# Two graph layers on 5000 nodes: layer 1 in units of 125 adjacency rows over all columns

**Profiler page.** The page is one execution under the profiler, slowest core; times in us unless marked ns, Lnnn a source line. Parts: engine busy times, 40 slices in busy tenths (PEclk is TensorE's granted clock), DMA queues, the critical chain, the costliest instruction groups (busy, mean ns, idle before and its releaser), DMA issues.

```text
span 765.0 us, 17705 instructions
## 1 busy us (share of the span) xinstructions
PE 660.3 (86%) x6527; PEld 574.8 (75%) x6527; DVE 622.5 (81%) x1339; ACT 560.5 (73%) x738; POOL 124.3 (16%) x167
## 2 busy tenths in 40 slices
PE   0385899999999999992577999999999999999992
PEld 0274789889889889881456788888888888888882
DVE  7584676777766767766799999999999999999982
ACT  1285577777777777673687989797979797988882
POOL 3543332332233323100221000000000000000000
PEclk9999899999999999995799999999999999999997
DMA  9799999999999999702001230303041000000000
GB/s 183 71 95 143 153 143 156 210 162 163 207 115 114 115 97 102 71 2 55 15 1 61 89 132 16 148 0 147 0 159 43 13 0 13 2 13 5 8 11 16
DMA packets 52790, 62.15 MB, mean 81 GB/s; under 512 B 10839, under 2 KB 51337, under 8 KB 51462
## 3 DMA queue, kind: packets, MB, share of 16 engines
q0 software_dynamic: 27920, 25.10, 36.3%
q1 hardware_dynamic: 23856, 35.99, 13.8%
q10 hardware_dynamic: 966, 0.42, 0.2%
HBM read 121.14 MB, written 15.41 MB: 178 GB/s over the span
## 4 chain that ended last, share of the span: by engine, by line
PE 72%; DVE 11%; issue 5%; ACT 5%; DMA 4%; POOL 2%; DVEq 0%; ACTq 0%; POOLq 0%
PE ps L527 41%; PE ps L453 19%; PE ps L438 10%; DVE arena L965 4%; ACT mask L612 2%; DMA class_code<-mask 2%; DVE arena L796 2%; DVE arena L926 1%; PE ps L470 1%; DMA arena<-in_L_gnn_h_dram 1%; DVE stage L814 1%; ACT arena L681 1%; PE ps L463 1%; ACT arena L575 1%; DVE xs L830 1%
## 5 line engine op out<-in xcount | busy, mean ns | idle before, releaser
L527 PE MATMUL ps<-arena 128*128 128x258 f16 x3200 | 362.3, 274 | 27.2 <-DVE arena L978 10.8
L527 PEld LDWEIGHTS ps<-arena 128*128 128x128 bf16 x3200 | 309.4, 97 | 80.1 <-issue 14.8
L965 DVE SCALAR_TENSOR_TENSOR arena<-arena,mask 128x500 bf16<-128x500 f32 x400 | 282.2, 746 | 0.2
L612 ACT ACTIVATE mask<-ps 128x1000 fp8e5<-128x1000 f32 x200 | 199.5, 1002 | 78.1 <-PE ps L438 78.0
L453 PE MATMUL ps<-arena 128*128 128x257 f16 x1600 | 213.5, 276 | 20.1 <-DVE stage L814 12.2
L671 ACT ACTIVATE arena<-arena 128x1000 bf16<-128x1000 bf16 x200 | 198.6, 1037 | 35.2 <-PE ps L527 18.0
L926 DVE TENSOR_SCALAR arena<-mask 128x1000 bf16 (+1 forms) x200 | 144.2, 721 | 81.4 <-ACT mask L612 76.8
L453 PEld LDWEIGHTS ps<-arena 128*128 128x128 bf16 x1600 | 148.0, 98 | 44.3 <-DVE stage L814 14.7
L438 PE MATMUL ps<-arena 128*128 128x125 bf16 x1600 | 126.0, 221 | 16.1 <-DMA arena<-class_code 15.8
L438 PEld LDWEIGHTS ps<-arena 128*128 128x128 fp8e5 x1600 | 108.6, 99 | 22.8 <-issue 15.9
L327 POOL DMA_DIRECT2D arena<-in_adj_dram x100 | 77.3, 777 | 137.8 <-PE ps L438 133.8
(11 more groups left out here) (115 smaller groups left out, 261.7 us busy)
## 6 DMA issues: line engine op xcount, KB each, us to landing
arena<-in_adj_dram POOLq DMA_DIRECT2D x50, 437.5 KB, 12.5
mask_spill<-mask SPq DMA_DIRECT2D x5, 2500.0 KB, 12.8
mask<-mask_spill SPq DMA_DIRECT2D x5, 2500.0 KB, 9.0
xs<-in_x_dram SPq DMA_DIRECT2D x10, 256.0 KB, 7.1
arena<-in_L_gnn_h_dram SPq DMA_DIRECT2D x10, 256.0 KB, 10.0
arena<-in_adj_dram POOLq DMA_DIRECT2D x50, 50.8 KB, 13.6
arena<-f_row SPq DMA_DIRECT2D x10, 248.0 KB, 6.2
out_dram<-xs SPq DMA_DIRECT2D x10, 248.0 KB
```

What stands on the lines that cost most here:

```text
L527: last = nc.tensor.matmul(acc_b[:, t, m, :], src[:, p % 4, j, t * ST:t * ST + P], xm[:, k, m].rearrange("p h c -> p (h c)"), start=(k == 0 ...
L612: nc.scalar.activation(mask[:, dsn(g % HALF, 1), 2 * s:2 * s + 2, :].rearrange("p s k c -> p (s k) c"), sets[set_of("pair", s, first)][:, ...
L965: last = nc.vector.scalar_tensor_tensor(vbuf[:, p % 4, j, :], f1b[:, dsn(q % HALF * GW, GW)], nf2[:, k:k + 1], m, ALU.is_gt, ALU.add)
```

**Old kernel.**

| what | value |
|---|---|
| median of 3 runs | 764.85 us (764.13 to 766.06) |
| the profiled execution's own time | 767.05 us |
| its span in the profile | 765.0 us |
| mean granted TensorE clock | 0.97 |
| PE busy | 660.3 us (86%) |
| DVE busy | 622.5 us (81%) |
| ACT busy | 560.5 us (73%) |
| POOL busy | 124.3 us (16%) |
| packets of the adjacency's queue (q0) | 27920, 36.3% of 16 engines' span |

**Reference program.**

```python
def _L0_gnn_ref(input, A, h0, y):
    adj = A * (y @ y.T)
    row_l1 = jnp.maximum(jnp.sum(jnp.abs(adj), axis=1, keepdims=True), EPS)
    adj = adj / row_l1
    return (1.0 - AL) * (adj @ input) + AL * h0          # AL = 0.1

def _L1_gnn_ref(inputs, adj, cmt_weight, W, a1, a2):
    Wh = inputs @ W
    e = jax.nn.leaky_relu(Wh @ a1 + (Wh @ a2).T, negative_slope=0.2)
    scores = jnp.where(adj > 0, e, NEG_INF)
    return jax.nn.relu(jax.nn.softmax(scores, axis=-1) @ Wh)

h = jnp.maximum(_layernorm(x), 0.0)
x = x + _L0_gnn_ref(h, adj, L0_gnn_h0, L0_gnn_y)
h = jnp.maximum(_layernorm(x), 0.0)
return x + _L1_gnn_ref(h, adj, ...)
```

**Change tried.** Layer 1 works in units of 125 adjacency rows over all 5000 columns. A step fills and adds eight column tiles of one unit, so that a unit is five steps and a group of 500 rows twenty, as before. Units 0 and 1 are interleaved; from unit 2 on they follow each other. One accumulator bank is open for each unit, two are used in turn, and the six other banks hold three sets of transposed blocks, filled three steps ahead. Column tiles are 125 wide and no longer overlap; partitions 125 to 127 are zero. The adjacency is loaded by rows, in two pieces of 2004 and 2996 columns. `pick`, `gbuf` and the codes are fp8. ACT copies each unit's accumulator out (the copy by DVE is gone), `h0` is added after the update instead of ahead of it, and half of the first statistics runs inside the first three steps.

```diff
-ST = (GR - P) // (T - 1)
-DUP = P - ST
...
 HALF = GROUPS // 2
-CHUNK = 2 * GR
-PER_CHUNK = CHUNK // GR * T
-CHUNKS = N // CHUNK
-SLOTS = CHUNKS
+UNITS = GROUPS * T
+SLOTS = 5
+PITCH = N + 8
+CUT = 2 * 2 * GR + 4
+KS = 8
+OCT = NT // KS
+PER = T * OCT
+STEPS = UNITS * OCT
...
-SETS = 2
-LEAD = 2
+SETS = 3
+LEAD = 3
+ROWS_AT, WEIGHTS_AT = 15, 17
+DEVIATION_AT = 9
+SEQ = [(u, o) for o in range(OCT) for u in range(2)] + [(u, o) for u in range(2, UNITS) for o in range(OCT)]
+LAST = {u: s for s, (u, o) in enumerate(SEQ)}
+def extras(s):
+    p, l = s // PER - 1, s % PER
+    if p < 0:
+        return ()
+    return {ROWS_AT: (("rows", p),), WEIGHTS_AT: (("weights", p),)}.get(l, ())
+def all_turns():
+    order = [("octet", s) for s in range(LEAD)]
+    for s in range(STEPS):
+        if s + LEAD < STEPS:
+            order.append(("octet", s + LEAD))
+        order.extend(extras(s))
     return order
+TURNS = all_turns()
+TURN_OF = {what: i for i, what in enumerate(TURNS)}
...
-        abuf = at(10360, 5000, F8).rearrange("p (s t c) -> p s t c", s=SLOTS, t=T)
-        gbuf = at(16360, 2000, BF16).rearrange("p (s c) -> p s c", s=4)
-        pick = at(18360, 500, BF16).rearrange("p (s c) -> p s c", s=2)
+        abuf = at(10360, SLOTS * PITCH // 4, F8).rearrange("p (s c) -> p s c", s=SLOTS)
+        beyond = at(10360, SLOTS * PITCH // 4).rearrange("p (s c) -> p s c", s=SLOTS)[:, :, N // 4:PITCH // 4]
+        gbuf = at(16620, 1024, F8).rearrange("p (s k c) -> p s k c", s=4, k=KS)
+        pick = at(17644, 250, F8).rearrange("p (s c) -> p s c", s=2)
...
+        sums = [v.rearrange("p (t c) -> p t c", t=T)
+                for v in (stage[:, 0:T * (F + F1)], at(17894, T * (F + F1)))]
...
-        acc_a = ps[:, 4:8, 0:F + F1]
+        codes = nc.dram_tensor("class_code", (CODE, N), U8, kind="Internal").ap()
+        acc_a = [ps[:, 6 + i, 0:F + F1] for i in range(2)]
...
+                if 2 <= g + 1 < GROUPS:
+                    sp.wait_ge(blk_v, g * PER)
+                    sp.dma_start(pick[RB:P, (g + 1) % 2].bitcast(U8),
+                                 codes[:, (g + 1) * GR:(g + 2) * GR]).then_inc(pick_in[(g + 1) % 2], 16)
                 if g:
                     sp.wait_ge(h0_added, g)
                 else:
                     sp.wait_ge(h_set, GROUPS)
-                sp.dma_start(h0buf, rows(h0, g * GR, F)).then_inc(h0_in, 16)
+                load_tiles(h0buf, h0, g, h0_in)
                 if g < HALF:
-                    sp.wait_ge(mask_set, (g + 1) * PAIRS)
+                    sp.wait_ge(mask_set, (g + 1) * PER)
                     sp.dma_start(spill[g], mask[:, g].rearrange("p k c -> p (k c)").bitcast(U8)
-                                 ).then_inc(spilled, 16)
-                    sp.wait_ge(spilled, (g + 1) * 16)
+                                 ).then_inc(spilled[g], 16)
...
-            def load(n):
-                g, col = n // CHUNKS, n % CHUNKS * CHUNK
-                if n >= SLOTS:
-                    pool.wait_ge(blk_v, (n - SLOTS + 1) * PER_CHUNK // 2)
+            nc.gpsimd.affine_select(out=diag, in_=diag, compare_op=ALU.not_equal, fill=EDGE,
+                                    base=0, pattern=[[-1, RB]], channel_multiplier=1).then_inc(diag_set, 1)
+            def load(u, piece):
+                if u >= SLOTS and piece == 0:
+                    pool.wait_ge(blk_v, LAST[u - SLOTS] + 1)
+                c0, c1 = ((0, CUT), (CUT, N))[piece]
                 for lo, hi in ((0, WIDE), (WIDE, RB)):
-                    pool.dma_start(abuf[lo:hi, n % SLOTS],
-                                   bass.AP(tensor=adj.tensor, offset=adj.offset + (g * GR + lo) * N + col,
-                                           ap=[[N, hi - lo], [RB * N, T], [1, CHUNK]])
-                                   ).then_inc(adj_in[n % SLOTS], 16)
-                pool.dma_start(abuf[RB:P, n],
-                               bass.AP(tensor=codes.tensor, offset=codes.offset + n * CHUNK,
-                                       ap=[[N, CODE], [0, T], [1, CHUNK]])).then_inc(codes_in, 16)
-                pool.dma_start(pick[RB:P, g % 2],
-                               bass.AP(tensor=codes.tensor, offset=codes.offset + g * GR,
-                                       ap=[[N, CODE], [1, GR]])).then_inc(pick_in[g % 2], 16)
+                    pool.dma_start(abuf[lo:hi, u % SLOTS, c0:c1], adj[u * RB + lo:u * RB + hi, c0:c1]
+                                   ).then_inc(adj_in[u % SLOTS][piece], 16)
...
-            pool.wait_ge(x_in[2], 16)
-            load(0)
-            load(1)
-            pool.wait_ge(code_out, 16)
-            pool.wait_ge(pick_set, 1)
-            load_pick(0)
-            for n in range(SLOTS):
-                load_codes(n)
-            for n in range(2, SLOTS):
-                load(n)
-            load_pick(1)
+            pool.wait_ge(x_in[GROUPS - 2], 16)
+            for piece in range(2):
+                for u in range(2):
+                    load(u, piece)
             low_h(0)
-            for n in range(SLOTS, SLOTS + CHUNKS):
-                for c in (2 * (n - SLOTS) + 1, 2 * (n - SLOTS) + 2):
-                    if c < GROUPS:
-                        low_h(c)
-                load(n)
-            for n in range(SLOTS + CHUNKS, GROUPS * CHUNKS):
-                g = n // CHUNKS
-                if n % CHUNKS == 0:
-                    add_parts(g - 2)
-                    load_pick(g)
-                load(n)
+            low_h(1)
+            for u in range(2, SLOTS):
+                load(u, 0)
+                load(u, 1)
+                low_h(2 * u - 2)
+                low_h(2 * u - 1)
+            low_h(8)
+            low_h(9)
+            for u in range(SLOTS, UNITS):
+                load(u, 0)
+                load(u, 1)
+                if u % T == 0 and u // T >= 2:
+                    add_parts(u // T - 2)
...
-            def fill(g, s, first):
-                n = g * CHUNKS + 2 * s // PER_CHUNK
-                if 2 * s % PER_CHUNK == 0:
-                    pe.wait_ge(adj_in[n % SLOTS], 32 * (n // SLOTS + 1))
-                    if n == 0:
-                        pe.wait_ge(codes_in, 16 * CHUNKS)
+                    pe.wait_ge(wh_out, n + 1)
+            def banks_of(what):
+                i = TURN_OF[what] % SETS
+                return ps[:, 2 * i:2 * i + 2, :]
+            def fill(s):
+                u, o = SEQ[s]
+                g, t = u // T, u % T
                 if s == 0:
-                    pe.wait_ge(pick_in[g % 2], 16 * (g // 2 + 1))
-                set_free(g, "pair", s, first)
-                banks = sets[set_of("pair", s, first)]
-                for j in range(2):
-                    k = 2 * s + j
-                    c = k // T % (CHUNK // GR) * GR + ST * (k % T)
-                    for t in range(T):
-                        last = nc.tensor.matmul(banks[:, j, t * RB:(t + 1) * RB],
-                                                abuf[:, n % SLOTS, t, c:c + P],
-                                                pick[:, g % 2, t * RB:(t + 1) * RB], start=True, stop=True)
+                    pe.wait_ge(codes_in, 16)
+                    pe.wait_ge(pads_set, 1)
+                    pe.wait_ge(pick_set, 1)
+                if o == 0:
+                    pe.wait_ge(adj_in[u % SLOTS][0], 32 * (u // SLOTS + 1))
+                    if t == 0:
+                        pe.wait_ge(pick_in[g % 2], 16 * (g // 2 + 1))
+                if o == 2:
+                    pe.wait_ge(adj_in[u % SLOTS][1], 32 * (u // SLOTS + 1))
+                set_free(("octet", s))
+                banks = banks_of(("octet", s))
+                for i in range(KS):
+                    k = o * KS + i
+                    c = k // T * GR + k % T * RB
+                    last = nc.tensor.matmul(banks[:, i // 4, i % 4 * RB:(i % 4 + 1) * RB],
+                                            abuf[:, u % SLOTS, c:c + P], pick[:, g % 2, t * RB:(t + 1) * RB],
+                                            start=True, stop=True)
                 last.then_inc(blk_v, 1)
-            def add(g, s, first):
-                if first and 2 * s % T == 0:
-                    pe.wait_ge(h_set, 2 * s // T + 1)
-                pe.wait_ge(g_set, g * PAIRS + (s + 1))
-                for j in range(2):
-                    k = 2 * s + j
-                    for t in range(T):
-                        if k == 0 and not first and t % 2 == 0:
-                            pe.wait_ge(staged_v if t else staged_a, g)
-                        last = nc.tensor.matmul(acc_a[:, t, :],
-                                                gbuf[:, s % 4, j * GR + t * ST:j * GR + t * ST + P],
-                                                hm[:, k, 0:F + F1], start=(k == 0), stop=(k == NT - 1))
-                        if k == NT - 1 and t % 2:
-                            last.then_inc(group_done, 1)
+            def add(s):
+                u, o = SEQ[s]
+                if u == 0:
```

(227 more changed lines are left out.)

237 lines of the change are left out of this document (95 added, 142 removed).

**Effect.** The changed kernel takes 746.56 us (746.13 to 749.07) against 764.91 us before.

A forecast was written before the change was run, and what follows sets the result against it. Layer 1 was taken as bound by PE, with step time unchanged. Terms -12 - 3 - 7 + 13 + 6 + 1 = -2, and 1 to 2 us less from the codes' single load, gave about -4: 761 us, 80% range 750 to 774.

The forecast's parts named there:

- Layer 2 keeps its matmuls and casts and should not move.: Layer 2, after layer 1: matmuls and casts unchanged, so no change in time was forecast.
- The codes' way out and back: Start: codes still go out (15.78 us before) and return, one cast more, one load instead of five: 1 to 2 us less.
- The stretch in which `hm` is made: Start of layer 1: two units instead of four, casts 7 us less, statistics about 6 more, ten steps left after it 13 more.
- The wait for `h0`: First copy out of the accumulators, where PE waited for `h0` (10.26 us to land): wait goes, about 12 us with its tail.
- Hand-over of groups: Layer 1 group boundaries: two accumulators in turn and three steps of lead may give back half of PE's idle time, 3 us.
- ... layer 1 is bound by PE.: Layer 1 once running: PE busy 58.37 of 60 us, matmuls and casts per step kept, so the same time for a step.
- The late `h0` between the layers: Path between layer 1 and layer 2: adding `h0` late costs about 1 us more.
- Addresses no longer at multiples of four bytes: Weights and masks at 125-element steps: 0.05 us slower on each of 200 steps, start's hold-up not shortened, 775 us; slower overall 0.30.

**Why the prediction was wrong.**

I forecast 761 us (750 to 774) and the kernel takes 746.56 us, 18.3 us less than before. The direction was right, the gain was nearly five times the one forecast. The main cause of the outcome is not the tiling in units: with three things of the change put into the kernel before, `h0` added late and the stores of the codes and of the results cut at partition 112, that kernel took 751.93 instead of 764.40 us, 12.5 of the 18.3 us. The cut stores alone took 8.5 us off, the late `h0` alone 5.0. Everything else, the units with their two accumulators in turn and three steps of lead and also the fp8 codes with one load back and the new order of the start, adds 5.4 us net; it was not divided further by a run.

The steps that failed are the start, which was to become 10.5 us longer and became 1.5 us shorter, and the last store, which had no term at all.

- *"Layer 2 keeps its matmuls and casts and should not move."* Its matmuls did not (380.9 and 381.0 us), but I never costed the last store. From the last matmul to the end it took 14.3 us before and 10.4 after, 3.9 us that were missing from the sum. With only the stores cut in the kernel before, the end came to the same 10.4 us, and its DMA slices went from two tenths busy to eight and nine.
- *The codes' way out and back: 1 to 2 us less.* This is the most mis-sized term. The first block fill came at 22.5 us instead of 30.8, or of 29.0 in a second profile of the same start. With the stores cut in the kernel before it came at 25.4 us, and at 25.6 with the late `h0` too. So the cut is worth 3.4 to 5.4 us. I had read the 15.78 us of the store as a fixed price and looked only at the number of loads. The other 3 us, from fp8 codes, one load back and the order of issue, were not taken apart.
- *The stretch in which `hm` is made: 7 us less for casts, 6 more for statistics, then 13 us more of steps left.* The 13 us were right (12.7), by some luck: 160 matmuls at the 58.37 us for 680 that I named are 13.7 us. The stretch became 5.9 us shorter where I had summed to 1. DVE's busy time in it fell by 2.2 us (28.2 to 26.0) and its idle time by 3.7 (7.7 to 4.0); I had counted work alone and no waits. Why the waits shrank so much was not tested.
- *The wait for `h0`: 12 us with its tail.* The mechanism was right and the size nearly. The step in which PE waits went from 10.7 to 1.3 us. The tail is the clock: behind the wait it was granted at 0.50 and the next nineteen steps took 28.9 us against 27.5 in a later group. By these rows wait and tail are worth about 10 us. With the late addition alone the kernel before gained only 5.0 us, since its denser steps gave 0.3 us a group back.
- *Hand-over of groups: 3 us.* From step 40 to the last `add` layer 1 became 3.1 us shorter, but that number is luck: two errors cancelled. An undisturbed group became 1.6 us shorter, 13 us over eight of them, and 9.9 us were lost again, as the next point says. PE's waits for the accumulators' copies, 0.8 us a group, are gone, and with two steps of lead instead of three the group was back at 29.33 us.
- *"... layer 1 is bound by PE."* I gave the loads of adjacency no term and no rival. That held in the kernel before, which never waited for adjacency in the steady groups. With groups of 27.86 us PE catches up with the loads while a spill of 2.5 MB runs beside them; a load then lands 28.9 us after its issue. With the spill cut to almost nothing a load landed after 7.7 us, PE did not wait, and the changed kernel took 737.97 us: 8.6 us of the gain were given back there.
- *The late `h0` between the layers: 1 us more.* In the changed kernel nothing of it is seen; the stretch went from 26.3 to 26.0 us. With the late addition alone it took 26.8 us, about half of the forecast.
- *Addresses no longer at multiples of four bytes as the strongest risk.* Nothing shows that they cost time: DVE's cast went from 721 to 690 ns in the mean (median 681 and 683), ACT's from 1002 to 1008 ns, PE's weight loads kept 98 to 100 ns, a usual step went from 1.337 to 1.325 us. Element types and tile widths changed with the addresses, and no run changed them alone. What makes the step 0.012 us shorter was not tested.

**What to carry to other kernels.**

Read every store and load at the two ends of a kernel for how many of the engines it keeps busy: two tenths in a stretch that holds nothing else is a transfer on a few engines. Here cutting such stores at 112 partitions, a multiple of sixteen, was worth 8.5 us, for stores of 29 KB at the start and 248 KB at the end. When a change comes as one package, cost the small parts that ride along (a cut, an order, a place in a step) each by itself, at the point where they end a wait. When the bounding engine gets faster in a steady stretch, compare the time that its loads are issued ahead, in the new and shorter period, with their time from issue to landing, not with their share before. And look at TensorE's granted clock behind each long wait: the steps there can be slow too, and the wait is then worth more than its own length.

**What the runs showed of the hardware.**

The store of 248 KB from 124 partitions that ends the kernel before kept the sixteen DMA engines two tenths busy for some 5 us; as 224 KB from 112 partitions and 26 KB from 13 it kept them mostly eight to nine tenths busy for about 1.4 us. The Trainium skill, "DMA: Bandwidth & Descriptors", section "Why a DMA increments its semaphore by 16 and not by 1", says that a DMA runs on the largest number up to 16 that divides the slowest dimension of both sides. Worked out by that rule, as an estimate, 124 partitions use 4 engines, 125 use 5 and 112 use 16. The traces agree for the stores at the end: two tenths busy for the 124 partitions, eight and nine tenths for the 112, 3.9 us less at the end.

The codes' store took longer with more in flight: 29 KB from 125 partitions took 15.78 us beside the first loads of `x` and adjacency, 9.70 us when cut at 112, and at most 7 us uncut when the adjacency was held back. Held back, though, the adjacency stood in front of the codes' way in, which then took 9.80 us.

The DMA share was above 1 in the steady groups before (1.10, no wait for adjacency), 1.04 after with waits, and 1.01 with the spill cut to almost nothing and no wait. So this share alone did not tell whether PE would wait for the loads; the landing times did (28.9 us with waits, 7.7 us without, where the loads are issued about 28 us ahead).

TensorE's granted clock fell to its lower level, 1.2 GHz, when PE had stood: to 0.50 behind the 8.2 us wait for `h0` (24 matmuls in 4.0 us, against 79 in 6.5 us once it was back), and to 0.51 for 3.4 us behind the 3.9 us wait for adjacency. Behind the waits of 2.5 and 1.0 us for adjacency it stayed at 1.00. In the kernel with `h0` late the stretch from 60 to 80 us, in which the wait had been, was granted 1.00.

Fewer and longer packets (27920 to 12800 in the adjacency's queue) went with a share of the engines' time of 252 instead of 278 us (33.8% of 744.6 and 36.3% of 765.0), a saving of a tenth, not a half.
